# The maxima of the first attention unit inside the last four blocks of the projections

**Trace summary.** The page is one execution under the profiler, slowest core; times in us unless marked ns, Lnnn a source line. Parts: engine busy times, 40 slices in busy tenths (PEclk is TensorE's granted clock), DMA queues, the critical chain, the costliest instruction groups (busy, mean ns, idle before and its releaser), DMA issues.

```text
span 1677.5 us, 22693 instructions
## 1 busy us (share of the span) xinstructions
PE 1440.7 (86%) x7356; PEld 616.1 (37%) x7356; DVE 1067.9 (64%) x2627; ACT 955.0 (57%) x1264; POOL 323.3 (19%) x455
## 2 busy tenths in 40 slices
PE   4776499999979997999999999999999986409992
PEld 2555255555546662122222222222222224306661
DVE  3432566655533325899999999999999706513334
ACT  1342377666644441188777777787778883204551
POOL 4001100000044431000000000000000003753552
PEclk9996599999989997599999999999999997559996
DMA  9920000000003325000000000000000010123425
GB/s 290 191 61 1 0 1 1 1 1 1 1 12 82 88 82 114 0 20 20 20 19 17 13 21 17 17 17 19 20 20 1 2 51 12 50 84 85 109 55 168
DMA packets 67565, 74.78 MB, mean 45 GB/s; under 512 B 8272, under 2 KB 54385, under 8 KB 67071
## 3 DMA queue, kind: packets, MB, share of 16 engines
q1 hardware_dynamic: 63103, 65.39, 14.5%
q0 software_dynamic: 4352, 8.02, 1.6%
HBM read 37.38 MB, written 36.75 MB: 44 GB/s over the span
## 4 chain that ended last, share of the span: by engine, by line
PE 54%; DVE 28%; issue 8%; POOL 4%; ACT 3%; DMA 2%; SPq 0%; DVEq 0%; POOLq 0%; ACTq 0%
DVE m L1703 22%; PE banks L1180 7%; PE banks L1137 6%; PE banks L1023 6%; PE banks L1091 5%; PE banks L1315 4%; PE banks L1323 3%; PE banks L890 3%; PE banks L891 3%; PE banks L892 3%; POOL slot_rows L619 3%; PE banks L884 3%; PE banks L1166 2%; PE banks L908 2%; PE banks L1046 1%
## 5 line engine op out<-in xcount | busy, mean ns | idle before, releaser
L1703 DVE TENSOR_REDUCE m<-banks 128x1 f32<-128x512 f32 x1024 | 633.7, 682 | 34.9 <-PE banks L1137 34.9
L802 ACT ACTIVATE shared<-banks 128x1024 f32<-128x1024 f32 x512 | 498.3, 1022 | 134.9 <-PE banks L1166 134.9
L1137 PE MATMUL banks<-shared 48*128 48x512 bf16 x1024 | 355.4, 403 | 26.9 <-DMA shared<-k_parts 10.0
L1166 PE MATMUL banks<-shared 51*128 51x512 bf16 x1024 | 277.7, 384 | 4.4 <-ACT shared L802 3.5
L1180 PE MATMUL banks<-shared,v_unit 128*9 128x512 f32 x2048 | 268.6, 596 | 0.9 <-ACT shared L802 0.5
L1137 PEld LDWEIGHTS banks<-shared 48*128 48x128 bf16 x1024 | 78.7, 94 | 430.5 <-DVE m L1703 383.1
L1581 DVE TENSOR_TENSOR shared<-shared,banks 128x512 f32<-128x512 f32 x128 | 87.9, 687 | 94.4 <-ACT shared L731 76.0
L1023 PE MATMUL banks<-shared,moe_w 128*128 128x512 f32 x288 | 146.7, 592 | 0.0
L722 ACT ACTIVATE shared<-banks 128x512 f32<-128x512 f32 x144 | 85.8, 596 | 89.2 <-PE banks L892 89.2
L872 ACT ACTIVATE shared<-banks,ffn_b 128x360 f32<-128x360 f32 x96 | 53.8, 560 | 108.4 <-PE banks L1315 107.4
L890 PE MATMUL banks<-part,up_lo 128*128 128x512 f32 x144 | 106.1, 737 | 0.0
(11 more groups left out here) (253 smaller groups left out, 1899.5 us busy)
## 6 DMA issues: line engine op xcount, KB each, us to landing
slot_rows<-far_row SPq DMA_DIRECT2D x1, 8910.0 KB, 64.9
shared<-slot_rows SPq DMA_DIRECT2D x16, 556.9 KB, 6.5
q_parts<-shared SPq DMA_DIRECT2D x48, 128.0 KB, 2.3
k_parts<-shared SPq DMA_DIRECT2D x48, 128.0 KB, 2.3
shared<-q_parts SPq DMA_DIRECT2D x64, 96.0 KB, 2.6
shared<-k_parts SPq DMA_DIRECT2D x64, 96.0 KB, 2.7
token_rows<-zero_row SPq DMA_DIRECT2D x1, 4096.0 KB, 75.7
shared<-token_rows SPq DMA_DIRECT2D x16, 256.0 KB, 5.7
```

The source lines that it names most:

```text
L802: act.activation(PB[:, p0:p0 + 2 * BLK], bank(pair_of_banks, 2), ACT.Exp, scale=SCALE1).then_inc(M["d_read"], 1)
L1137: pe.matmul(bank(BANK[u, i]), QS[rows, q0:q0 + P], KS[rows, k0:k0 + BLK], start=True, stop=True)\
L1166: last = pe.matmul(bank(first + hh), KS[rows, k0:k0 + P], QM[rows, q0:q0 + BLK], start=True, stop=True)
L1703: dve.tensor_reduce(m_2[:, i:i + 1], bank(BANK[u, i]), AX_X, ALU.max).then_inc(M["d_maxread"], 1)
```

**Timings so far.**

| what | before |
|---|---|
| median of 3 runs | 1683.44 us (1682.23 to 1684.09) |
| the profiled execution: time, span | 1679.3 us, 1677.5 us |
| mean granted clock of TensorE | 0.913 of full speed |
| busy: TensorE / VectorE / ScalarE / GpSimd | 1440.7 / 1067.9 / 955.0 / 323.3 us |
| VectorE's maxima (L1703), 1024 reductions | 633.7 us, 682 ns each |
| TensorE's scores for the maxima (L1137), 1024 matmuls | 355.4 us, 403 ns each |
| ScalarE's exponentials (L802), 512 | 498.3 us, 1022 ns each |

**Task.**

```python
def _mlp(x, w1, b1, w2, b2):
    h = jax.nn.gelu(x @ w1 + b1, approximate=False)
    return h @ w2 + b2
...
q = split_heads(_mlp(x, q_w1, q_b1, q_w2, q_b2))
k = split_heads(_mlp(x, k_w1, k_b1, k_w2, k_b2))
v = split_heads(_mlp(x, v_w1, v_b1, v_w2, v_b2))
attn = jnp.einsum('bhqd,bhkd->bhqk', q, k) * scale
attn = jax.nn.softmax(attn, axis=-1)
out = jnp.einsum('bhqk,bhkd->bhqd', attn, v)
```

**Modification.** The 64 items of unit 0 move into blocks 4 to 7 of the projections, 16 to a block, in banks 6 and 0 between these banks' other uses. The loads of the first four units' parts are issued by SyncE after the stores of blocks 1, 3, 5 and 7, in place of after all stores; the wait for all stores moves to ScalarE, ahead of its first exponential, since the exponentials overwrite the parts. GpSimd makes the parts of the maxima ahead of the copies of the values. The loops over blocks on TensorE, VectorE and SyncE in the projections become straight code. The diff, without what is only moved:

```diff
@@ -55,6 +55,14 @@
 FILL0 = 2
 UNITS = NB * NG
 PBUFS = 6
+FIRST0 = NBLK // 2
+BANKS0 = {0: (6, 0), 1: (6, 0), 2: (6, 0), 3: (6, 0), 4: (0,), 5: (0,), 8: (6,), 9: (6,), 10: (6, 0), 11: (6, 0)}
+ITEMS0, BANK0 = {}, []
+for _it in range(FIRST0, NBLK):
+    for _i, _banks in BANKS0.items():
+        ITEMS0[_it, _i] = range(len(BANK0), len(BANK0) + len(_banks))
+        BANK0.extend(_banks)
+assert len(BANK0) == UNIT_MAX
 MAXBANKS = (4, 5, 7)
 VW = HD + 1
 
@@ -313,11 +321,11 @@
         def count_banks():
 
             fill, read, bank_of, free = {}, {}, {}, {}
-            frees = {which: 0 for which in MAXBANKS}
+            frees = {which: 0 for which in (0, 6) + MAXBANKS}
 
             def take(key):
-                which = min((w for w in MAXBANKS if frees[w] is not None), key=lambda w: frees[w])
-                fill[key], bank_of[key], free[key], frees[which] = len(fill), which, frees[which], None
+                which = BANK0[key[1]] if key[0] == 0 else min(MAXBANKS, key=lambda w: frees[w])
+                fill[key], bank_of[key], free[key] = len(fill), which, frees[which]
 
             def give(key):
@@ -387,16 +395,6 @@
-            sp.sem_inc(M["c_stored"], 1)
-            with sp.Fori(0, NBLK) as it:
-                store_parts(it)
-
-
-            sp.wait_ge(M["c_stored"], NBLK * 2 * NT * 16 + 1)
-            sp.wait_ge(M["c_v9"], NBLK)
-            sp.wait_ge(M["ks_made"], NBLK)
-            sp.wait_ge(M["filled_sb"], 9)
-
...
-            for g in range(NG):
-                load_unit(0, g, False)
+            sp.sem_inc(M["c_stored"], 1)
+            for it in range(NBLK):
+                store_parts(it)
+                if it == 1:
+                    sp.wait_ge(M["c_stored"], 2 * 2 * NT * 16 + 1)
+                    sp.wait_ge(M["filled_sb"], 9)
+                if it % 2:
+                    sp.wait_ge(M["ks_made"], it + 1)
+                    load_unit(0, it // 2, False)
+            sp.wait_ge(M["c_stored"], NBLK * 2 * NT * 16 + 1)
             with sp.Fori(1, NB) as b:
@@ -585,12 +591,12 @@
                 stand(pool, "d_nstep", base + 4)
                 pool.tensor_scalar(q3[:, :, :, HR + 2], r3, -1.0, None, ALU.mult).then_inc(M["d_nm3"], 1)
 
+            for pair in range(2):
+                maximum_parts(0, pair)
             pool.wait_ge(M["c_v9"], NBLK)
             for g in range(2):
                 stage_values(0, g)
 
-            for pair in range(2):
-                maximum_parts(0, pair)
             for u in range(1, UNITS):
                 if u >= 2:
                     stage_values(u // NG, u % NG)
@@ -809,6 +815,7 @@
 
             for pair in range(2):
                 max_row(0, 0, pair)
+            act.wait_ge(M["c_stored"], NBLK * 2 * NT * 16 + 1)
             for u in range(UNITS):
                 exp_unit(u)
             sums_out(NB * NG - 1, 1)
@@ -1091,8 +1098,37 @@
                 pe.matmul(bank(DOWN1[mat]), mlp_w2[:, i * P:(i + 1) * P], c_g[(half * N1 + i) % HELD1],
                           start=(j == 0), stop=(j == HC - 1)).then_inc(M["c_down"], 1)
...
 
-            def turn_values(it):
+            def max_scores(u, i):
+
+                pair, t, kh, hh = i // 32, i // 4 % BT, i // 2 % 2, i % 2
+                slot = u % NG
+                if i == 0:
+                    pe.wait_ge(d_loaded[slot], (u // NG + 1) * 8 * 16)
+                if FREE[u, i]:
+                    pe.wait_ge(M["d_maxread"], FREE[u, i])
+                rows = slice(hh * TILE_ROWS, hh * TILE_ROWS + HR)
+                q0 = (slot * 2 + pair) * S + t * P
+                k0 = (slot * 2 + pair) * S + kh * BLK
+                pe.matmul(bank(BANK[u, i]), QS[rows, q0:q0 + P], KS[rows, k0:k0 + BLK], start=True, stop=True)\
+                  .then_inc(M["d_maxfill"], 1)
+
+            def maxima0(it, i):
+
+                for n in ITEMS0.get((it, i), ()):
+                    if BANK0[n] == 6 and i >= 8:
+                        pe.wait_ge(M["c_v9"], it)
+                    if BANK0[n] == 0 and i >= 10 and it < NBLK - 1:
+                        pe.wait_ge(M["c_mod"], it + 2)
+                    max_scores(0, n)
+
+            def maxima0_read(it, i):
+
+                if it >= FIRST0:
+                    pe.wait_ge(M["d_maxread"], READ[0, ITEMS0[it, i][-1]] + 1)
+
+            def turn_values(it, turned_in):
                 pe.wait_ge(M["c_bias"], it * 3 + 3)
+                maxima0_read(*turned_in)
                 turn(6, c_qf[0], KT, "c_vturned")
 
             def projections(b, first_batch, last_batch):
@@ -1106,36 +1142,24 @@
                         elif not first:
                             down1(it - 1, 1 - half, N1 + i - LAG1, False)
                         if i == 5 and not first:
-                            turn_values(it - 1)
+                            turn_values(it - 1, (it, 3))
                         if i == 7 and not (last_batch and half):
+                            maxima0_read(it, 5)
                             tokens1_in(it + 1)
+                        maxima0(it, i)
 
             pe.wait_ge(M["mlp_lo"], 1)
             pe.wait_ge(M["ld_l1"], 80)
             pe.wait_ge(M["b_added"], NBLK)
             tokens1_in(0)
-            projections(0, True, False)
-            with pe.Fori(1, NB - 1) as b:
-                projections(b, False, False)
-            projections(NB - 1, False, True)
+            for b in range(NB):
+                if b == NB // 2:
+                    pe.wait_ge(M["filled_sb"], 9)
+                projections(b, b == 0, b == NB - 1)
             for i in range(N1 - LAG1, N1):
                 down1(NBLK - 1, 1, i, False)
-            turn_values(NBLK - 1)
-
-
-            def max_scores(u, i):
...
@@ -1209,8 +1233,6 @@
                 last = pe.matmul(PS[:, b * P:(b + 1) * P], mcol(1, 5, b).broadcast_to([P, P]), ident[:, :], start=True, stop=True)
             last.then_inc(M["mod_rows_mm"], 1)
             pe.wait_ge(M["filled_sb"], 11)
-            for i in range(UNIT_MAX):
-                max_scores(0, i)
             pe.wait_ge(M["mod_rows"], 1)
             for pair in range(2):
                 max_turn(0, 0, pair)
@@ -1661,35 +1683,6 @@
...
+            def maxima0(it, steps):
+
+                for i in steps:
+                    for n in ITEMS0.get((it, i), ()):
+                        reduce_item(0, n)
+
+            def projections(it, first, more):
+                if more:
+                    tokens1_out(it + 1, (0, 1, 2))
+                maxima0(it, (0, 1))
+                if not first:
+                    matrix_out(it - 1, 2, False)
+                if more:
+                    stand(dve, "c_turned", it + 1)
+                    tokens1_out(it + 1, (3,))
+                maxima0(it, (2, 3, 4))
+                if not first:
+                    values_out(it - 1)
+                maxima0(it, (5,))
+                matrix_out(it, 0, first)
+                fill_keys(it)
+                maxima0(it, (8, 9))
+                matrix_out(it, 1, first)
+                maxima0(it, (10, 11))
+
+            tokens1_out(0)
+            dve.wait_ge(M["rows_made"], 2)
+            dve.memset(V9[:, :].rearrange("p (n k) -> p n k", k=VW)[:, :, HD:], 1.0).then_inc(M["rows_made"], 1)
+            dve.wait_ge(M["rows_made"], 3)
+            for it in range(NBLK):
+                projections(it, it == 0, it < NBLK - 1)
+            matrix_out(NBLK - 1, 2, False)
+            values_out(NBLK - 1)
+
+
+            dve.wait_ge(M["c_v9"], NBLK)
@@ -1719,8 +1750,6 @@
-            for i in range(UNIT_MAX):
-                reduce_item(0, i)
             for i in range(AHEAD):
                 reduce_item(1, i)
```

More of the change, by code:

```diff
@@ L1116, in _ @@
             tokens1_in(0)
-            projections(0, True, False)
-            with pe.Fori(1, NB - 1) as b:
-                projections(b, False, False)
-            projections(NB - 1, False, True)
+            for b in range(NB):
+                if b == NB // 2:
+                    pe.wait_ge(M["filled_sb"], 9)
+                projections(b, b == 0, b == NB - 1)
             for i in range(N1 - LAG1, N1):
                 down1(NBLK - 1, 1, i, False)
-            turn_values(NBLK - 1)
-            def max_scores(u, i):
[L1128 to L1138, removed]
+            turn_values(NBLK - 1, (NBLK - 1, 11))
             def max_turn(u, slot, pair):
@@ L1662, in fill_keys @@
                 dve.tensor_copy(KS[:, ds(it * S, S)], head_rows[:, 2:3].broadcast_to([P, S])).then_inc(M["ks_made"], 1)
[L1664 to L1691, removed]
             def join_maxima(u, pair, n):
@@ L1709, in reduce_item @@
                     join_maxima(u, 1, READ[u, 63] + 1)
+            def maxima0(it, steps):
[29 more added lines that the diff above has]
+            dve.wait_ge(M["c_v9"], NBLK)
+            dve.memset(bank(6), 0.0)
             def divide(u, qh):
```

**Outcome.** Change in run time: -1.3%.

| what | before | after |
|---|---|---|
| median of 4 executions, first session | 1683.15 us | 1661.12 us (1657.65 to 1662.09) |
| ratio, 95% interval | | 0.9873 [0.986, 0.9886] |
| again in a later session (7 and 4 executions) | 1682.79 us | 1658.39 us (1656.05 to 1659.32) |
| ratio, 95% interval | | 0.9853 [0.9835, 0.9871] |
| profiled execution: span | 1677.5 us | 1655.9 us |

The change made the kernel 22.0 us faster in the first session and 24.4 us in the second. The forecast was 1654 us, a gain of 29.4 us.

A forecast was written before the change was run, and what follows sets the result against it. It took TensorE to bound the projections and VectorE the first unit's maxima (38.4 us of reductions). TensorE's 13.8 plus 6 us move 637.07 to about 657; the scores begin 29.5 us earlier, giving 1654 us, range 1646 to 1664.

The forecast's parts named there:

- Where the path goes: From the last key product to the 16 scores ahead: end of GpSimd's last parts near 661.3, scores begin near 667.3.
- 6 us for two pairs, parts and turn: Ahead of the 16 scores: GpSimd's maximum parts for two pairs and the turn take about 6 us; one pair took 4.2.
- the loads would be off the path: Behind the projections: loads off the path, and the wait for stores, landing about 667, ends ahead of the first exponential.
- What TensorE pays for the items: In the projections: 60 matmuls of 512 columns, 0.23 us each, ahead of the last key product, 13.8 us.
- The waits at the hand-over of banks: In the projections: TensorE stands still while VectorE is at normalising steps or a bias; 1 to 2 us per block, 6 in all.
- the work is the same: Behind the start of the 16 scores ahead: work unchanged, so no time gained or lost there.
- 29.5 us up to the 16 scores ahead: Start of the 16 scores behind the turned maxima: from 696.82 to near 667.3, 29.5 us earlier.
- The way to the other side: In the projections: each item costs matmul plus reduction in a row, 64 x 0.83 = 53 us, time 1687 us; slower 0.03.

**Why the prediction was right in kind, with one path wrong, and 7 us too low.**

The main cause of the measured gain of 22.0 us (24.4 us in a second session) is that the 64 reductions of the first unit, 38.4 us during which VectorE was the bound, no longer stand between the projections and the attention, while TensorE's stretch ahead grew by 24.6 us only. With the early loads kept but the items put back behind the projections the kernel took 1673.3 us beside 1681.51 us of before. By the traces, 24.07 us are gained between the start of the fourth-last block of the projections and the third group of products with the values. 9.8 us of them come with the early loads (the first reduction no longer waits for the last stores and the first loads, and starts 10.0 us earlier) and 14.3 us with the items in the projections.

**Where the path goes: half right, and the length by luck.** The forecast said that behind the last key product the path would be the bias, GpSimd's parts of k, its parts of the maxima for two pairs and the turn, about 10.4 us. The length was 10.7 us (663.58 to 674.27), but the path was another. GpSimd had the first pair's parts at 670.00 us and the second's at 671.91, and the first turn, which needs the first pair only, began at 672.34. It waited for TensorE's own tail, which the forecast left out. Behind the key bias came two reductions, the last scores, the last six products down to v (2.79 us), the bias of v, the turned values and the products of the modulation rows, and then ScalarE's copy of these rows, which ended at 672.24. In the kernel before, that copy ran at 643.59 us, and the 64 items stood between it and the turn. With reductions of 8 columns the first pair's parts were there at 665.31 us and the turn still began at 667.16, 0.10 us behind that copy. The forecast's 6 us for two pairs, parts and turn, was too long for that path as well: GpSimd took 3.9 us (668.01 to 671.91), and with one turn of about 1 us (1.93 us for two) I estimate 4.9 us, so that the path over GpSimd would have been 9.3 us long. That it was foreseen too long and that TensorE's longer tail was left out nearly cancelled. The forecast also said that the loads would be off the path, and they were: no load stands in the chain of waits of the kernel after from 540 to 700 us.

**What TensorE pays for the items: the mis-sized term.** The forecast took 0.23 us for each of 60 matmuls, 13.8 us in all. The bill is by visit, not by matmul. A step makes one of the 12 hidden chunks of a block, and TensorE works one or two items, a visit, at its end. A visit lengthens a step from 1.555 to 2.07 us, 0.52 us, and 38 of 40 visits stand ahead of the last key product, 38 x 0.515 = 19.6 us. With scores of 8 columns in place of 512 a visit still cost 0.31 us, and the kernel took 1651.68 us. On the other hand the second item of a visit was free, since the two lie in different rows of the array: with both in the same rows, steps of two items took 2.29 us and the kernel 1662.45 us. The two errors ran against each other (38 x 0.515 in place of 60 x 0.23), and the sum was 5.8 us too small.

**The waits at the hand-over of banks: right, slightly high.** The forecast gave 1 to 2 us to a block, 6 us in all. Measured were 1.06 + 0.58 us in three blocks, next to nothing in the last, 5.0 us in all, 1.0 us less than foreseen. With reductions of 8 columns they vanished, the kernel took 1653.36 us beside 1681.51 us of before, and the third group of value products came 4.9 us earlier. They stand where foreseen: one where the items' reductions follow VectorE's normalising, the other where they follow the key bias. Up to the last key bias TensorE's stretch grew by 24.6 us, where 19.8 us were foreseen, and this 4.8 us is the larger part of the miss.

**Behind the projections "the work is the same": wrong by a small term.** The change put a wait for the stores ahead of ScalarE's first exponential. The load of the exponential's table, 1.28 us, ran before at 697.89 us, 9 us ahead of its exponential; now it ran at 684.26 us, when the scores were there. The wait for the scores had moved onto the load; that the added wait did this is my reading of the two programs. Of its price 0.6 us remained in the steady pace: with one tiny exponential ahead of the wait, the load ran at 676.65 us and the value products came 0.59 us earlier; the kernel's times, 1657.1 and 1658.39 us, do not tell the two apart. The Trainium skill, on the page "ScalarE: Activation LUTs", section "What ACT_TABLE_LOAD costs", gives 1283 ns for the load and some 1380 ns more for a drain. The trace agrees with the first figure (1.28 us). No drain shows: with the load taken off the path, the first exponential came 1.23 us earlier and not 2.66, and the load then began at 676.65 us, 0.01 us behind the end of the copy ahead of it.

**The sum.** Foreseen were 29.5 us up to the 16 scores ahead. Less 4.8 us on TensorE and 0.3 us behind the key bias (10.7 in place of 10.4) that is 24.4 us, and the traces show 24.5 us from the start of the fourth-last block to these scores. Less 0.6 us at the table load it is 23.8 us, and the traces show 24.07 us up to the third group of value products; the 0.3 us between them stays unexplained. The profiled execution of after was 2.4 us later already in the first layer (73.53 against 71.11 us), which the change leaves alone, and 1.94 us later at the fourth-last block; its span is 21.6 us shorter. Of the 24.07 - 21.6 = 2.5 us between gain and span, 0.5 us behind the third group stays unexplained. The medians gave 22.0 and 24.4 us. That the scatter between executions makes the rest of the miss against the first of them was not tested.

**The way to the other side** was that each item would cost its matmul and its reduction in a row, 53 us. This happened only in two steps of a block (3.13 and 2.65 us), in three of the four blocks.

**What to carry to other kernels.**

Work that moves into a stretch which another engine fills is priced by what it adds to that engine's steps, not by its own streaming time: count the visits, measure one, and put as much as the banks hold into each. When a long stage is taken out, follow every engine's program to the next common point, and not only the engine that is expected to end last: here TensorE's leftover products and a copy on ScalarE decided, which had ended tens of microseconds ahead before. Where small matmuls come in pairs, put the two into different rows of the array. When a wait is added in front of the first use of another function on ScalarE, look in the new trace where the table load runs; here it came to run behind the scores, on the path.

**What the runs showed of the hardware.**

- Two matmuls with 48 rows each, one in rows 0 to 47 and one in rows 64 to 111, with different banks as outputs, ran at the same time: 0.39 us for both, against 0.60 us when both were in the same rows. The Trainium skill, on the page "TensorE: Matmul & The Clock Gate", section "The mechanism", says that matmuls in different row groups overlap and start about 4 ns apart, and the trace agrees that they overlap.
- Such a pair between full-height matmuls lengthened the step by 0.52 us with 512 columns and by 0.31 us with 8, so that 0.31 us did not go with the columns. A single one of 512 columns cost 0.52 us as well.
- Longer TensorE steps ate into the waits for VectorE: with 0.22 us more in each of the first three steps of a block, the step that waits was 0.22 us shorter (2.91 against 3.13 us).
- TensorE's granted clock was at 0.50 (1.2 GHz) in both kernels while the 16 items ahead ran at VectorE's pace: at 680 to 690 us after, with TensorE busy for 9.51 of 10 us in the rows, and at 700 to 706 us before. In the kernel after it was 0.74 at 690 to 692 us and 1.00 (2.4 GHz) at 692 to 696 us, behind the first exponentials. The first group of value products took 1.89 us at the lower clock, and the later ones 1.05 us.
